# Turning a paged-attention kernel's cached keys by block copies and a 32x32 block transpose

**Profiler page.** How to read it: one execution, slowest core, us unless ns; L and a number is a source line. 1 busy time by engine, 2 the same in 40 slices (tenths; PEclk the granted TensorE clock), 3 DMA queues, 4 the chain that set the end, 5 groups by cost and what they waited for, 6 DMA issues and landing times.

```text
span 1165.1 us, 20371 instructions
## 1 busy us (share of the span) xinstructions
PE 1129.3 (97%) x6720; PEld 991.0 (85%) x6720; DVE 931.3 (80%) x2680; ACT 751.3 (64%) x2144; POOL 645.5 (55%) x765
## 2 busy tenths in 40 slices
PE   5789999999999999999999999999999999999997
PEld 2678888888888888888988888888888888888885
DVE  8787787877878788887878778787787878888774
ACT  3476676766766676665766667676676667666563
POOL 7565465555655556555655556555565555655541
PEclk9899999999999999999999999999999999999999
DMA  5120120211112012021021212021011201201100
GB/s 198 55 91 19 37 73 19 91 37 27 65 37 89 21 37 73 19 91 37 19 73 37 73 38 73 20 91 37 25 67 38 87 24 37 73 19 46 55 19 28
DMA packets 15625, 61.07 MB, mean 52 GB/s; under 512 B 1824, under 2 KB 2464, under 8 KB 13600
## 3 DMA queue, kind: packets, MB, share of 16 engines
q0 software_dynamic: 9216, 33.56, 9.2%
q1 hardware_dynamic: 6304, 26.21, 6.3%
HBM read 57.67 MB, written 2.10 MB: 51 GB/s over the span
## 4 chain that ended last, share of the span: by engine, by line
PE 90%; DVE 6%; ACT 1%; issue 1%; ACTq 0%
PE score_ps L369 17%; PE proj_ps L297 13%; PE proj_ps L299 13%; PE proj_ps L298 13%; PE turn_ps L383 10%; PE o_ps L297 7%; PE o_ps L298 6%; PE o_ps L299 6%; PE score_ps L345 2%; PE turn_ps L359 2%; DVE pt_lo L688 1%; DVE wo_lo L254 1%; DVE wqkv_lo L254 1%; PE score_ps L350 1%; PE turn_ps L426 0%
## 5 line engine op out<-in xcount | busy, mean ns | idle before, releaser
L943 POOL TENSOR_SCALAR probs<-probs,row_inv 128x640 f32<-128x640 f32 x256 | 207.7, 814 | 258.8 <-DVE row_inv L710 258.7
L528 ACT ACTIVATE probs<-probs,row_bias,inv_rms 128x640 f32<-128x640 f32 x256 | 235.3, 919 | 86.4 <-DVE row_bias L705 85.7
L523 ACT ACTIVATE pt_hi<-turn_ps 128x512 fp32r<-128x512 f32 x320 | 188.7, 591 | 154.7 <-PE turn_ps L383 154.7
L688 DVE TENSOR_TENSOR pt_lo<-turn_ps,pt_hi 128x512 fp32r<-128x512 f32 x320 | 218.1, 686 | 59.8 <-ACT pt_hi L523 54.7
L698 DVE CUSTOM_DVE_ANT_0 probs<-score_ps,mask 128x640 f32<-128x640 f32 x256 | 208.8, 816 | 8.0 <-PE score_ps L369 1.3
L297 PE MATMUL proj_ps<-wqkv_hi,xt_hi 128*128 128x256 f32 (+1 forms) x512 | 179.4, 350 | 7.1 <-DVE xt_lo L802 7.1
L383 PE MATMUL turn_ps<-const,probs 128*128 128x128 f32 x1280 | 181.5, 272 | 1.5 <-POOL probs L943 1.2
L299 PE MATMUL proj_ps<-wqkv_hi,xt_lo 128*128 128x256 f32 (+1 forms) x512 | 173.7, 339 | 0.0
L298 PE MATMUL proj_ps<-wqkv_lo,xt_hi 128*128 128x256 f32 (+1 forms) x512 | 172.3, 336 | 0.0
L383 PEld LDWEIGHTS turn_ps<-const,probs 128*128 128x128 f32 x1280 | 152.9, 140 | 20.6 <-POOL probs L943 1.4
L297 PE MATMUL o_ps<-pt_hi,v_hi 128*128 128x512 f32 x320 | 132.9, 415 | 7.8 <-DVE pt_lo L688 7.8
(11 more groups left out here) (108 smaller groups left out, 2379.7 us busy)
## 6 DMA issues: line engine op xcount, KB each, us to landing
w_raw<-w_qkv SPq DMA_DIRECT2D x7, 1536.0 KB, 6.5
w_raw<-w_o SPq DMA_DIRECT2D x8, 1024.0 KB, 4.9
out<-acc SPq DMA_DIRECT2D x8, 256.0 KB, 2.0
probs<-x_t SPq DMA_DIRECT2D x2, 512.0 KB, 5.1
probs<-x_t SPq DMA_DIRECT2D x1, 1024.0 KB, 10.8
w_raw<-w_qkv SPq DMA_DIRECT2D x1, 1024.0 KB, 13.9
kv_raw<-kv,rows_now POOLq DMA_INDIRECT x64, 4.4
w_raw<-w_qkv SPq DMA_DIRECT2D x1, 512.0 KB, 7.2
```

The source lines that it names most:

```text
L523: nc.scalar.activation(pt_hi[:, (s.at + k) % 2, :], turn_ps[:, k % 2, :], ACT.Copy).then_inc(p_hi, 1)
L528: nc.scalar.activation(row, row, ACT.Exp, bias=row_bias[:, s.slot, h:h + 1], scale=inv_rms[:, s.slot, h:h + 1], accum_out=row_sum[:, s.slo ...
L688: nc.vector.tensor_tensor(pt_lo[:, slot, :], turn_ps[:, k % 2, :], pt_hi[:, slot, :].bitcast(F32), ALU.subtract).then_inc(p_lo, 1)
L943: nc.gpsimd.tensor_scalar(row, row, row_inv[:, s.slot, h:h + 1], 1.0, ALU.mult, ALU.mult).then_inc(p_scaled, 1)
```

**Timings so far.**

| | before |
|---|---|
| median of 3 runs (lowest to highest), us | 1166.95 (1166.19 to 1167.83) |
| the profiled execution: its time, its span, us | 1166.86, 1165.1 |
| busy, share of the span: TensorE, VectorE, ScalarE, GpSimd | 97%, 80%, 64%, 55% |
| the chain that ended last: TensorE, VectorE, ScalarE | 90%, 6%, 1% |
| mean granted TensorE clock | 0.993 of full speed |
| DMA packets, of them under 512 B | 15625, 1824 |
| SyncE's DMA issues after the start | 7 + 8 weight loads, 8 stores |

**Task.**

```python
x = x + (x @ B[ids].T) @ A[ids].T                       # LoRA, rank 16
q, k, v = x @ Wq.T, x @ Wk.T, x @ Wv.T                  # 32, 8 and 8 heads of 128
q, k = rope(rmsnorm(q, q_norm_w), pos), rope(rmsnorm(k, k_norm_w), pos)
k_all = concat(k_cache[block_table], k)                 # 512 cached keys + 128 new ones
v_all = concat(v_cache[block_table], v)
scores = einsum('bqhd,bkhd->bhqk', q, repeat(k_all, 4)) * 128 ** -0.5
probs = softmax(where(valid, scores, -1e30))
o = einsum('bhqk,bkhd->bqhd', probs, repeat(v_all, 4))
x = x + o.reshape(8, 128, 4096) @ Wo.T
```

**Modification.** SyncE gets sixteen more copies for each step. Copy (j, a) moves the 32 keys of partitions 32a to 32a+31, elements 32j to 32j+31 of the head dimension, of all four key tiles, to partitions 32j to 32j+31 of `key_blocks`, which takes the place of `lora_bt`. VectorE then transposes each 32x32 block of the 128x512 buffer in one instruction into `key_turned` (the place of `lora_at`), ahead of `lo_probs` in each body. ScalarE takes the upper part from there and GpSimd the lower part, at the end of its body; `turn_keys` on TensorE and the old `lo_keys` on VectorE are gone. `key_blocks` and `key_turned` have one buffer each. The weight loads of SyncE are issued between the copies of the steps. `kq_turned` and `kq_lo` count two events a step in place of three.

```diff
+            def move_blocks(s):
+                sp.wait_ge(gathered[s.slot], gather_count(s))
+                if s.at == 0:
+                    sp.wait_ge(down_done, 2)
+                else:
+                    sp.wait_ge(blocks_turned, s.count(1, 0))
+                for j in range(P // 32):
+                    for a in range(P // 32):
+                        sp.dma_start(key_blocks[32 * j:32 * j + 32, :].rearrange("p (q a c) -> p q a c", q=KT, a=P // 32)[:, :, a, :],
+                                     kv_raw[32 * a:32 * a + 32, s.slot, 0:KT, 32 * j:32 * j + 32]).then_inc(blocks_moved, 16)
+            move_blocks(Step(0))
+            def body(i):                      # on SyncE
+                fetched = i + 3
...
+                if fetched.real:
+                    move_blocks(fetched)
...
             def scores(s, h):
                 if h == 0:
-                    pe.wait_ge(kq_lo, s.count(3, 3))
+                    pe.wait_ge(kq_lo, s.count(2, 2))
+                    pe.wait_ge(keys_lo, s.count(1, 1))
...
                 if ahead.real:
-                    turn_keys(ahead)
                     turn_new_key(ahead)
...
             def split_keys(s):
-                act.wait_ge(kq_turned, s.count(3, 1))
-                nc.scalar.activation(kt_hi[:, 0:L], score_ps[:, 0, 0, :], ACT.Copy).then_inc(kq_hi, 1)
+                act.wait_ge(blocks_turned, s.count(1, 1))
+                act.wait_ge(scores_done, (s - 1).count(REP, REP))
+                nc.scalar.activation(kt_hi[:, 0:L], key_turned[:], ACT.Copy).then_inc(keys_hi, 1)
...
-            def lo_keys(s):
-                dve.wait_ge(kq_hi, s.count(3, 1))
-                nc.vector.tensor_tensor(kt_lo[:, 0:L], score_ps[:, 0, 0, :], kt_hi[:, 0:L].bitcast(F32),
-                                        ALU.subtract).then_inc(kq_lo, 1)
+            def turn_blocks(s):
+                dve.wait_ge(blocks_moved, s.count(256, 256))
+                if s.at:
+                    dve.wait_ge(keys_lo, s.count(1, 0))
+                nc.vector.transpose(key_turned[:], key_blocks).then_inc(blocks_turned, 1)
...
+                if ahead.real:                # on VectorE: after rotate_k and the start's sums, before lo_probs
+                    turn_blocks(ahead)
...
             def gather(s):
-                pool.wait_ge(kq_turned, (s - 2).count(3, 2))
+                pool.wait_ge(blocks_moved, (s - 2).count(256, 256))
                 pool.wait_ge(v_split, (s - 2).count(1, 1))
...
+            def lo_keys(s):                   # on GpSimd
+                pool.wait_ge(keys_hi, s.count(1, 1))
+                nc.gpsimd.tensor_tensor(kt_lo[:, 0:L], key_turned[:], kt_hi[:, 0:L].bitcast(F32),
+                                        ALU.subtract).then_inc(keys_lo, 1)
...
                     scale_probs(after, 3)
+                if ahead.real:
+                    lo_keys(ahead)
```

More of the change, by code:

```diff
@@ L127, in program @@
         lora_bt = sb("lora_bt", [P, CH, P])
+        key_blocks = lora_bt[:].rearrange("p c n -> p (c n)")
         lora_at = sb("lora_at", [P, HID])
@@ L146, in program @@
         kv_raw = sb("kv_raw", [P, 2, KT + 1, KVW])
+        key_turned = lora_at
         kt_hi = sb("kt_hi", [P, NK], F32R)
@@ L222, in program @@
         masked, bias_ready, inv_ready = sem("masked"), sem("bias_ready"), sem("inv_ready")
+        blocks_moved, blocks_turned, keys_hi, keys_lo = (
+            sem("blocks_moved"), sem("blocks_turned"), sem("keys_hi"), sem("keys_lo"))
         v_hi_ready = sem("v_hi_ready")
@@ L278, in _ @@
             sp.dma_start(w_in[:, :, 0:QW], w_first[:, :, 0:QW]).then_inc(w_loaded, 16)
[L280 to L285, removed]
+            def move_blocks(s):
[11 more added lines that the diff above has]
+                fetched = i + 3
+                if i.at == -1:
+                    wait_weights(sp, 0, IN_PIECES)
+                    sp.dma_start(w_raw[:, 0:REP * HID], w_o[0]).then_inc(w_loaded, 16)
+                if fetched.real:
+                    move_blocks(fetched)
+                if i.real and i.batch == 1 and i.group + 1 < HK:
+                    wait_weights(sp, i.group, PIECES)
+                    sp.dma_start(w_raw[:], w_qkv[i.group + 1]).then_inc(w_loaded, 16)
+                if i.real and i.batch == NB - 2 and i.group + 1 < HK:
+                    wait_weights(sp, i.group + 1, IN_PIECES)
+                    sp.dma_start(w_raw[:, 0:REP * HID], w_o[i.group + 1]).then_inc(w_loaded, 16)
+            bodies(body)
             for b in range(NB):
@@ L338, in q_projection, with turn_new_key @@
                 last.then_inc(q_proj_done, 1)
-            def turn_keys(s):
+            def turn_new_key(s):
                 pe.wait_ge(masked, (s - 1).count(REP, 3))
[L343 to L348, removed]
                 pe.wait_ge(k_ready, s.count(1, 1))
@@ L355, in turn_queries @@
                 else:
-                    pe.wait_ge(kq_lo, (s - 1).count(3, 3))
+                    pe.wait_ge(kq_lo, (s - 1).count(2, 2))
                 pe.wait_ge(q_ready, s.count(1, 1))
@@ L376, in turn_probs @@
                 if k == 1 and (s + 1).real:
-                    pe.wait_ge(kq_lo, (s + 1).count(3, 3))
+                    pe.wait_ge(kq_lo, (s + 1).count(2, 2))
                 elif k < 2:
@@ L508, in split_keys @@
             def split_keys(s):
-                act.wait_ge(kq_turned, s.count(3, 1))
-                nc.scalar.activation(kt_hi[:, 0:L], score_ps[:, 0, 0, :], ACT.Copy).then_inc(kq_hi, 1)
+                act.wait_ge(blocks_turned, s.count(1, 1))
+                act.wait_ge(scores_done, (s - 1).count(REP, REP))
+                nc.scalar.activation(kt_hi[:, 0:L], key_turned[:], ACT.Copy).then_inc(keys_hi, 1)
             def split_new_key(s):
-                act.wait_ge(kq_turned, s.count(3, 2))
+                act.wait_ge(kq_turned, s.count(2, 1))
                 nc.scalar.activation(kt_hi[:, L:NK], score_ps[:, 0, 1, 0:P], ACT.Copy).then_inc(kq_hi, 1)
             def split_queries(s):
-                act.wait_ge(kq_turned, s.count(3, 3))
+                act.wait_ge(kq_turned, s.count(2, 2))
                 nc.scalar.activation(qt_hi[:], turn_ps[:, 1, :], ACT.Copy).then_inc(kq_hi, 1)
@@ L654, in rotate_q @@
                 dve.wait_ge(q_proj_done, s.count(1, 1))
-                dve.wait_ge(kq_turned, (s - 1).count(3, 3))
+                dve.wait_ge(kq_turned, (s - 1).count(2, 2))
                 rotate(s, REP, proj_ps[:].rearrange("p (h d) -> p h d", h=REP), 0, q_cos, q_sin, q_rotated)
@@ L668, in newton @@
                                                op0=ALU.add, op1=ALU.mult).then_inc(ready, 1)
-            def lo_keys(s):
-                dve.wait_ge(kq_hi, s.count(3, 1))
-                nc.vector.tensor_tensor(kt_lo[:, 0:L], score_ps[:, 0, 0, :], kt_hi[:, 0:L].bitcast(F32),
-                                        ALU.subtract).then_inc(kq_lo, 1)
+            def turn_blocks(s):
[3 more added lines that the diff above has]
+                nc.vector.transpose(key_turned[:], key_blocks).then_inc(blocks_turned, 1)
             def lo_new_key(s):
-                dve.wait_ge(kq_hi, s.count(3, 2))
+                dve.wait_ge(kq_hi, s.count(2, 1))
                 nc.vector.tensor_tensor(kt_lo[:, L:NK], score_ps[:, 0, 1, 0:P], kt_hi[:, L:NK].bitcast(F32),
@@ L680, in lo_queries @@
             def lo_queries(s):
-                dve.wait_ge(kq_hi, s.count(3, 3))
+                dve.wait_ge(kq_hi, s.count(2, 2))
                 nc.vector.tensor_tensor(qt_lo[:], turn_ps[:, 1, :], qt_hi[:].bitcast(F32),
@@ L876, in body @@
                 if ahead.real:
-                    lo_keys(ahead)
                     lo_new_key(ahead)
@@ L931, in scale_k @@
                 pool.wait_ge(k_scale_ready, s.count(1, 1))
-                pool.wait_ge(kq_turned, (s - 2).count(3, 2))
+                pool.wait_ge(kq_turned, (s - 2).count(2, 1))
                 nc.gpsimd.tensor_scalar(kv_raw[:, s.slot, KT, 0:P], k_sum[:], inv_rms[:, s.slot, REP:REP + 1], 1.0,
```

**Forecast.** The prediction took TensorE to bound the kernel, at 90% of the chain that ended last. A gain of 28 us less about 9 us took 1166.95 us to 1148 us, with a range from 1138 to 1212 us.

**Outcome.** Change in run time: +2.6%.

The change makes the kernel slower: 1198.01 us (median of 4 runs, 1196.18 to 1199.67) against 1167.21 us before, a ratio of 1.0264 with a 95% interval of 1.0246 to 1.0282.

A forecast was written before the change was run, and what follows sets the result against it.

The forecast's parts named there:

- four transposes fewer: TensorE's chain in every step: removing four transposes of cached keys saves 0.44 us, at most 28 us over 64 steps.
- The block transpose costs VectorE what the old subtraction did: VectorE, ahead of the first two lower parts of the probabilities: equal length, may hold TensorE 6 to 13 us in all.
- GpSimd's subtraction is free: End of GpSimd's body: the new subtraction takes about 1.3 us where GpSimd idles, so it costs nothing.
- The gather lands 4.4 us after its issue: Gather ahead of the copies in a step: issued at 617.1, it lands at 621.5.
- Sixteen copies take 9.5 us from the gather's landing: SyncE's queue: sixteen issues take 7.5 us, a transfer lands about 2.0 us after its issue, so copies land at 631.0.
- 1.5 us of slack: Head of VectorE's body: copies land at 631.0, the block transpose is reached at 632.9, or 0.44 us sooner now.
- The issue length: SyncE's queue: one copy issue takes 0.42 us, 0.47 with the gap to the next.
- The landing: Copies to the buffer: a transfer lands about 2.0 us after its issue.
- The way to the other side: Queue or DMA engines: 128-run copies cost 0.65 us and more, VectorE and TensorE wait, 1210 us; slower by over 0.2%: 0.36.
- the likeliest case: Whole kernel: copies land in time and it takes 1148 us; chance of faster by over 0.2% is 0.58.
- the sign: Whole kernel, decided by the copies: faster by over 0.2% 0.58, within 0.2% 0.06, slower by over 0.2% 0.36.

**Why the prediction was wrong.**

The main cause of the slowdown is that VectorE waited in program order, at the head of its body, for sixteen block copies that SyncE cannot issue in time. As changed, the kernel took 1198.01 us, with 59.6 us of such waits in 47 of 64 steps. With all the work kept and only the block transpose moved to just ahead of the accumulation, it took 1138.45 us and VectorE waited for no copy. With the transpose left at the head and eight copies in place of sixteen (half of the keys left uncopied) it took 1141.95 us, again without a wait; with sixteen copies of half the bytes it took 1195.66 us and waited 59.2 us. So without the wait the change gains 29.6 us on the kernel before (1168.01 us beside these runs), and with it it loses 30.8 us. That the first two times differ by just the 59.6 us of the waits is partly chance. In the profiled executions 51.8 us of the difference lie in the 60 steps behind the first accumulation, where VectorE waited 56.3 us, and 7.2 us ahead of it, where it waited 3.3 us.

**TensorE bounds the kernel, and four transposes fewer give 0.44 us a step, 28 us at most: right, and the size a little low.** Wherever nothing waits for copies, an ordinary step takes 16.72 us in place of 17.17. With the transpose moved, steps 0 to 60 took 1006.08 us against 1037.47, so 31.4 us are gained there: 27 us are the 60 times 0.45 us, and the rest came in the steps that split weights.

**The block transpose costs VectorE what the old subtraction did, but holds TensorE for 0.1 to 0.2 us a step by its place: half wrong.** It took 0.71 us against 0.69 for the subtraction. With eight copies in place of sixteen, the transpose still at the head, ordinary steps were as short as with the transpose moved (16.72 us), so the place itself cost nothing in them. The two kernels differ by 3.5 us in the medians and by 5.2 us in their profiled executions, and 4.4 us of that is the start: their first accumulations come at 101.40 and 97.03 us.

**GpSimd's subtraction is free: right in the ordinary steps.** It took 1.30 us. Behind its place GpSimd had waited for TensorE before the change, 129.4 us in 61 waits; after it 34.0 us in 54 waits were left.

**The gather lands 4.4 us after its issue: right in the median (4.35 us before, 4.52 after), but not in every step.** It took over 5 us in 12 of 64 steps before and in 17 after, mostly beside a weight load: 5.2 us in one step (issued at 621.53, the copies began at 626.73) and 6.56 us in another, and the copies began that much later.

**Sixteen copies take 9.5 us from the gather's landing: this is the step that failed.** The prediction put an issue at 0.47 us with its gap, sixteen at 7.5 us, added 2.0 us for landing and had 1.5 us of slack left. Measured were 0.60 us and 0.04 us of gap, so sixteen took 10.25 us in the median, and at least 11.5 us passed from the gather's landing until the copies were there, 12.3 us in one step that had a long issue among its sixteen. That is 2.0 to 2.8 us more than forecast and more than the slack. The issue length was read from one load at the start of the kernel, 0.42 us. It is not a constant of the queue, and the trace of the kernel before showed that already: its loads at the start took from 0.39 to 1.02 us, its later weight loads 0.33 us. The same weight loads were mostly issued in 0.53 us after the change. The landing, 1.85 us for a forecast 2.0, was right; since it is counted from the start of an issue, the sum also had the last issue in it twice, 0.5 us against itself.

**The way to the other side was named, with the wrong reason and too high a price.** It let a copy of 128 runs cost 0.65 us, sixteen take 10.4 us, and VectorE wait at the head of each body with TensorE behind it. The wait and the length of the sixteen issues came true. The runs as the reason did not: with 64 of them an issue took the same 0.60 us. Its price does not follow from its terms either: a microsecond a step on top of 1148 us gives 1212 us, but a microsecond a step beyond the gain, as it says, gives 1231 us. Measured were 17.63 us a step in the mean over 60 steps, against 17.29 before. What it left out can be read from the timeline, though no run isolates it: the gather for the next copies was issued at 638.96, while VectorE stood until 639.01 and TensorE behind it until 640.45. The lateness of that step does not delay this gather, so the next copies get that much more time. Of the 60 steps 14 still took 16.7 to 16.8 us, and the longest 20.75 us. The range ended at 1212 us and held the result; the likeliest case, and with it the sign, was wrong.

During the sixteen copies the queue of SyncE is the bound: the issues stand with gaps of 0.04 us. The Trainium skill, "Perfetto Trace Analysis", section "What "DMA-bound" means", says that the issuing engine's sequencer can itself be the bound and then shows solid DMA slices; the trace agrees with these gaps. The same section names large descriptors as what matters in that case. What was tried here is how many runs of 128 bytes a copy has, and not how large a run is: with half of them the issue stayed at 0.60 us, and only fewer issues (eight in place of sixteen, 1141.95 us) brought the time back.

How the 11.6 us that the start lost are shared out is settled in part only. With eight copies and no wait for them the first accumulation still came 8.7 us later than before, so about 2.9 us go with the late copies; with the transpose moved it came 4.4 us later. TensorE's idle time shows a part of what lies between: it stood 2.56 us for lower parts of the probabilities up to 72.48 us in the kernel after, and 2.55 us up to 73.92 us with eight copies, while with the transpose moved no such stretch stands there. So at the start the place at the head cost something without any late copy. What remains was not taken apart by a run.

**What to carry to other kernels.**

When work goes to a queue, multiply its issues by an issue time taken from the high end of what the trace shows (here 0.33 to 1.02 us, where 0.42 was taken and 0.60 measured), and add what else shares the path (weight loads beside a gather); when the slack that is left is smaller than the spread of that issue time, the sum has no sign yet. An instruction that waits for a transfer belongs where its engine would be idle anyway and as late as its users allow: the same sixteen copies cost 31 us or gained 30 us by the place of one instruction on VectorE. And when copies are late behind a queue whose issues stand back to back, cut the number of issues before the bytes: half the bytes brought 2 us here, half the issues 56 us.

**What the runs showed of the hardware that was not expected.**

- SyncE's issue did not get shorter with half the runs: 597 against 601 ns in the median for 64 and 128 runs of 128 bytes. About one in fifty, 20 and 21 of 1024, took over 0.9 us; the largest were 1.8 to 1.9 us in both.
- 147,456 more packets, mostly of 128 bytes, did not slow the engines in the ordinary steps. The SyncE queue's transfers went from 6.3% to 15.6% of the DMA engines' span, and steps without a wait were as short as the removed transposes make them (16.72 us).
- Idle stretches of TensorE at the start were followed by a lower clock, so that they are paid for a second time. In the kernel after, TensorE sat idle for 3.05 us up to 54.13 us, for the lower part of the queries from VectorE, and the granted clock from 54 to 58 us was 0.63 of full speed, between the levels of 2.4 and 1.2 GHz; before, it had idled 0.87 us there and kept 1.00. With eight copies it idled 3.36 us up to 54.31 us, and the clock from 56 to 60 us was 0.50, the lower level. Windows of the kernel after, of the one before, and of the one with eight copies (the window; its length; busy us of TensorE, its weight loads, VectorE, ScalarE and GpSimd; then the granted clock, DMA share and GB/s):

```profile
54.00:58.00 4.00, 3.87 (x15) 3.63 (x16) 3.17 (x12) 1.94 (x7) 0.46 (x1) 0.63 0.44 133
```

```profile
51.50:56.00 4.50, 4.44 (x24) 3.99 (x25) 2.98 (x15) 2.92 (x9) 0.82 (x2) 1.00 0.40 118
```

```profile
56.00:60.00 4.00, 4.00 (x14) 3.52 (x13) 2.61 (x11) 1.98 (x4) 0.32 (x1) 0.50 0.23 79
```

The Trainium skill, "TensorE: Matmul & The Clock Gate", section "What's actually happening", states the same two levels, with the lower one after idling; the traces agree with 0.63 and 0.50 behind the idle stretches.
